# Moving layer-norm work from ScalarE to VectorE and more row gathers to ScalarE in a graph-network kernel

### What is the reference?

```python
def _L0_gnn_ref(node_feats, edge_vec, edge_length, senders, receivers, ...):
    rhat = edge_vec / (jnp.linalg.norm(edge_vec, axis=-1, keepdims=True) + 1e-12)
    Y1 = SQ3 * rhat
    emb = _radial_embedding(edge_length)                  # E x 8
    h = jax.nn.silu(emb @ mlp_w0 + mlp_b0)
    h = jax.nn.silu(h @ mlp_w1 + mlp_b1)
    w = (h @ mlp_w2 + mlp_b2).reshape(-1, 4, MUL)
    s = node_feats[:, :MUL]
    v = node_feats[:, MUL:].reshape(-1, MUL, 3)
    xs = s @ W_up0 / f32(MUL) ** 0.5
    xv = jnp.einsum('nmc,mk->nkc', v, W_up1) / f32(MUL) ** 0.5
    ss = xs[senders]
    vv = xv[senders]
    m0 = w[:, 0] * ss
    m1 = w[:, 1][:, :, None] * ss[:, :, None] * Y1[:, None, :]
    m2 = w[:, 2][:, :, None] * vv
    m3 = w[:, 3] * (jnp.einsum('emc,ec->em', vv, Y1) / SQ3)
    msg_s = segment_sum(concatenate([m0, m3], axis=1), receivers, num_nodes)
    msg_v = segment_sum(concatenate([m1, m2], axis=1), receivers, num_nodes)
    out_s = msg_s @ W_out0 / f32(2 * MUL) ** 0.5
    out_v = jnp.einsum('nmc,mk->nkc', msg_v, W_out1) / f32(2 * MUL) ** 0.5
    return concatenate([out_s, out_v.reshape(-1, 3 * MUL)], axis=1) / 16
x = _layernorm(x + _L0_gnn_ref(x, edge_attr_3, edge_weight, src, dst, ...), axis=-1)
```

### What does the change do?

VectorE normalises the chunks, right after their statistics, with one scalar_tensor_tensor for each row of a partition; ScalarE keeps only the stores at the end. ScalarE gathers ten tiles by row instead of five (1280 rows instead of 640): sixteen rows in each of the sixteen units of a loop body, eight ahead of the copies of the transposes and eight behind them, where before it was twelve or eight rows in thirteen of sixteen units, all behind them. GpSimd gathers five tiles less. `by_row` has a fourth buffer, the list of ScalarE's row numbers a tile of its own, and TensorE's loop begins 16 units later, with those units as straight code.

```diff
--- before.py
+++ after.py
@@ -51,8 +51,9 @@
 LAST = IN_LOOP + BODY * BODIES
 SP_UNITS = tuple(range(IN_LOOP + 5, UNITS, BODY // 2))
 SP_ROWS = 16
-ACT_UNITS = tuple(range(IN_LOOP + BODY - 1, LAST, BODY))
-ACT_ROWS = (12, 8, 12, 8, 12, 8, 12, 8, 12, 8, 12, 8, 8)
+ACT_UNITS = tuple(range(IN_LOOP + 11, UNITS, BODY // 2))
+ACT_ROWS = 16
+PE_LOOP = IN_LOOP + BODY
 STATS_AFTER = 4
 NORM_AFTER = STATS_AFTER + 1
 RATE = 3 / 4
...
         meet_too = sb("meet_too", [1, 3, TILES])
 
         sp_ids = meet[:, :, :].rearrange("p a t -> p (a t)").bitcast(I32)[:, 0:(len(SP_UNITS) - 2) * P].rearrange("p (t e) -> p t e", e=P)
-        act_ids = meet_too[:, :, :].rearrange("p a t -> p (a t)").bitcast(I32)[:, 0:len(ACT_UNITS) * P].rearrange("p (t e) -> p t e", e=P)
-        ID_LISTS = ((sp_ids, SP_UNITS[2:], G - 1, BODY // 2), (act_ids, ACT_UNITS, G - 2, BODY))
+        act_ids = sb("act_ids", [1, len(ACT_UNITS), P], I32)
+        ID_LISTS = ((sp_ids, SP_UNITS[2:], G - 1, BODY // 2), (act_ids[:, :, :], ACT_UNITS, G - 2, BODY // 2))
         piece_int = sb("piece_int", [1, UNITS], I32)
         pieces = sb("pieces", [1, UNITS])
         meet_unit = sb("meet_unit", [1, UNITS])
@@ -171,7 +172,7 @@
         basis_all = sb("basis_all", [P, TILES, NB])
 
         sender = sb("sender", [P, SRING, G, D])
-        by_row = sb("by_row", [P, 3, D])
+        by_row = sb("by_row", [P, 4, D])
         basis = sb("basis", [P, 2, G * NB])
         dst_now = sb("dst_now", [P, 2, G])
         basisT = sb("basisT", [G * NB, 2, P])
@@ -247,7 +248,7 @@
         pool_passed = sem("pool_passed")
         sp_passed = sem("sp_passed")
         gathered = [[sem(f"gathered{b}_{i}") for i in range(G)] for b in range(2)]
-        row_in = [sem(f"row_in{b}") for b in range(3)]
+        row_in = [sem(f"row_in{b}") for b in range(4)]
         basis_staged = sem("basis_staged")
         basisT_ps = sem("basisT_ps")
         senderT_ps = sem("senderT_ps")
@@ -341,7 +342,7 @@
             missing = 2 if v % 2 == SKIPPED // G and i == SKIPPED % G else 0
             return slot_done[v % 2][i], 16 * (v // 2 + 2 - missing)
 
-        LANES = ((SP_UNITS, G - 1, (0, 1)), (ACT_UNITS, G - 2, (2,)))
+        LANES = ((SP_UNITS, G - 1, (0, 1)), (ACT_UNITS, G - 2, (2, 3)))
 
         def row_slot(u, i):
 
@@ -361,8 +362,8 @@
 
         def fetched_in_body(j, k, i):
 
-            to, count_first = fetched(IN_LOOP + k, i)
-            count_next = fetched(IN_LOOP + BODY + k, i)[1]
+            to, count_first = fetched(PE_LOOP + k, i)
+            count_next = fetched(PE_LOOP + BODY + k, i)[1]
             return to, count_first + (count_next - count_first) * j
 
         def ids_of(u, i):
@@ -486,10 +487,9 @@
                 single_rows(sp, mybir.EngineType.SP, first, G - 1, ids, SP_ROWS * step, SP_ROWS)
 
             def pair(j, rows=None):
-                if not isinstance(j, int) or j < PAIRS - 1:
-                    for h, b, now in orders_of(j + 1):
-                        with sp.If(now):
-                            store(h, b)
+                for h, b, now in orders_of(j + 1):
+                    with sp.If(now):
+                        store(h, b)
                 if rows is not None:
                     rows_of(*rows)
                 for h, b, now in orders_of(j + NORM_AFTER):
@@ -671,7 +671,7 @@
                     pe.wait_ge(senderT_ready, u)
                 for i in range(G):
                     if j is not None:
-                        pe.wait_ge(*fetched_in_body(j, k - IN_LOOP, i))
+                        pe.wait_ge(*fetched_in_body(j, k - PE_LOOP, i))
                     elif G * u + i == SKIPPED:
                         pe.wait_ge(sender_cleared, 1)
                     else:
@@ -755,10 +755,10 @@
                     project_out(u - 1, k - 1)
 
             turn(0, 0)
-            for u in range(IN_LOOP):
+            for u in range(PE_LOOP):
                 unit(u, u)
-            with pe.Fori(0, BODIES) as j:
-                for k in range(IN_LOOP, IN_LOOP + BODY):
+            with pe.Fori(0, BODIES - 1) as j:
+                for k in range(PE_LOOP, PE_LOOP + BODY):
                     unit(BODY * j + k, k, j=j)
             for u in range(LAST, UNITS):
                 unit(u, u, following=u < UNITS - 1)
@@ -845,7 +845,7 @@
                 act.activation(hid0[:, k % 2, :], ps_hid[:, 0:2, :].rearrange("p q e -> p (q e)"), ACT.Silu,
                                bias=bias0[:, :]).then_inc(hid0_ready, 1)
 
-            def unit(u, k, tail=False, meanwhile=None, body=None):
+            def unit(u, k, tail=False, body=None):
 
                 b = k % 2
                 if not tail:
@@ -858,67 +858,49 @@
                                    bias=bias1[:, :]).then_inc(hid1_ready, 1)
                 if k >= 1:
                     sums_out(u - 1, k - 1, 1)
-                if meanwhile is not None:
-                    meanwhile()
+                if body is not None:
+                    rows_of(body, k - IN_LOOP, 0)
                 if not tail and not (isinstance(u, int) and u + 1 >= UNITS):
                     turned(u + 1, k + 1, stage_next=not isinstance(u, int) or u + 3 < UNITS)
-                if body is not None and k - IN_LOOP < len(ACT_ROWS):
-                    rows_of(body, k - IN_LOOP)
+                if body is not None:
+                    rows_of(body, k - IN_LOOP, 1)
                 if k >= 1:
                     msg_out(u - 1, k - 1)
 
-            def rows_of(j, step):
-
-                if step == 0:
-                    act.wait_ge(senderT_ps, ACT_UNITS[0] + BODY * j - BODY + 1)
+            def rows_of(j, step, part):
+
+                first, at = ACT_UNITS[2 * step // BODY], step % (BODY // 2)
+                if at == 0 and part == 0:
+                    act.wait_ge(senderT_ps, first + BODY * j - BODY + 1)
                     act.sem_inc(act_passed, 1)
-                ids = act_ids[:, bass.ds(len(ACT_UNITS) - 1 - j, 1), :].rearrange("p t e -> p (t e)")
-                single_rows(act, mybir.EngineType.Activation, ACT_UNITS[0], G - 2, ids, sum(ACT_ROWS[:step]), ACT_ROWS[step])
+                ids = act_ids[:, bass.ds(len(ACT_UNITS) - 1 - 2 * step // BODY - 2 * j, 1), :].rearrange("p t e -> p (t e)")
+                single_rows(act, mybir.EngineType.Activation, first, G - 2, ids,
+                            ACT_ROWS * at + ACT_ROWS // 2 * part, ACT_ROWS // 2)
 
             act.wait_ge(prepared, 3)
             act.wait_ge(act_pre, 2)
             act.sem_inc(stats_ready, 2)
             act.sem_inc(normed_ready, 4)
 
-            def normalise(h, b, part, rows=ROWS, store=False):
+            def store(h, b, rows=ROWS):
 
                 c = 2 * h + b
-                if part == 0:
-                    act.wait_ge(shift_ready, c + 1)
-                    act.wait_ge(stored[b], 16 * h + 16)
-                quarter = bass.ds(2 * (h % 2) + b, 1)
-                half = (rows + 1) // 2
-                for r in (range(half, rows) if part else range(half)):
-                    mm = act.activation(normed[:, b, r, :],
-                                        total[:, quarter, r, :].rearrange("p b d -> p (b d)"), ACT.Identity,
-                                        scale=rstd[:, b, r:r + 1], bias=shift[:, b, r:r + 1])
-                if part == 0:
-                    return
-                mm.then_inc(normed_ready, 1)
-                if not store:
-                    return
                 act.wait_ge(normed_ready, c + 5)
                 act.wait_ge(stored[1 - b], 16 * h + 16 + 16 * b)
+                act.sem_inc(act_passed, 1)
                 to = out[bass.ds(N - CHUNK - c * STEP, CHUNK) if rows == ROWS else slice(0, REST), :]
                 act.dma_start(to.rearrange("(p r) d -> p (r d)", p=P),
                               normed[:, b, 0:rows, :].rearrange("p r d -> p (r d)")).then_inc(stored[b], 16)
 
             def pair(j, k, body=None):
-                order = act.value_load(dense_orders[0:1, bass.ds(j, 1)], min_val=0, max_val=2 * CHUNKS - 2)
                 for part in range(2):
-                    def dense():
-                        for b in range(2):
-                            with act.If((order // 2 if b else order) % 2):
-                                normalise(order // 4, b, part)
-
-                    unit(2 * j + part, k + part, meanwhile=dense, body=body)
+                    unit(2 * j + part, k + part, body=body)
 
             stage(0, 0)
             stage(1, 1)
             turned(0, 0)
             for u in range(IN_LOOP):
                 unit(u, u)
-            act.wait_ge(tables, 1)
             act.wait_ge(ids_in, 16 * len(ID_LISTS))
             with act.Fori(0, BODIES) as j:
                 for m in range(BODY // 2):
@@ -926,18 +908,16 @@
             for j in range(LAST // 2, PAIRS):
                 pair(j, 2 * j)
             unit(UNITS, UNITS, tail=True)
-            done = act.value_load(done_count[0:1, 2:3], min_val=0, max_val=CHUNKS)
```

(37 more changed lines are left out.)

### What does the profiler show before the change?

How to read it: one execution, slowest core, us unless ns; L and a number is a source line. 1 busy time by engine, 2 the same in 40 slices (tenths; PEclk the granted TensorE clock), 3 DMA queues, 4 the chain that set the end, 5 groups by cost and what they waited for, 6 DMA issues and landing times.

```text
span 1592.1 us, 31405 instructions
## 1 busy us (share of the span) xinstructions
PE 878.8 (55%) x6210; PEld 824.3 (52%) x6210; DVE 694.9 (44%) x2916; ACT 535.7 (34%) x1416; POOL 976.1 (61%) x792
## 2 busy tenths in 40 slices
PE   1089447427717726843762761871673476188293
PEld 1079447417616725743752761771673375177293
DVE  1476225217415624632741751651462273165184
ACT  1334123115404503521530540540352153045063
POOL 7427766763574574676466566557457646556766
PEclk7579779758858967976985985886797598589597
DMA  4246446633324324333343342432442333235244
GB/s 136 67 126 131 98 104 139 169 52 61 75 68 88 69 76 86 49 91 75 48 101 62 69 98 45 90 69 74 86 71 70 74 65 80 58 67 136 46 66 85
DMA packets 86256, 132.20 MB, mean 83 GB/s; under 512 B 17948, under 2 KB 70575, under 8 KB 84773
## 3 DMA queue, kind: packets, MB, share of 16 engines
q0 software_dynamic: 68304, 50.25, 24.0%
q1 hardware_dynamic: 15786, 78.10, 14.4%
q10 hardware_dynamic: 1963, 1.71, 0.4%
HBM read 78.35 MB, written 77.24 MB: 98 GB/s over the span
## 4 chain that ended last, share of the span: by engine, by line
SPq 23%; issue 21%; another core or an unknown queue 19%; PE 15%; ACTq 10%; ACT 6%; DMA 2%; POOL 1%; DVE 1%; POOLq 0%; DVEq 0%
SPq L378 16%; ACTq L378 7%; PE ps_sum L723 4%; SPq L374 3%; PE ps_hid L694 2%; PE ps_wts L710 2%; SPq L476 2%; PE ps_msg L735 2%; POOL acc L603 1%; PE ps_up L703 1%; DMA acc<-msg,index 1%; ACT normed L892 1%; ACTq L374 1%; PE ps_dst L668 1%
## 5 line engine op out<-in xcount | busy, mean ns | idle before, releaser
L603 POOL DMA_INDIRECT acc<-msg,index x391 | 615.2, 1574 | 489.9 <-issue 375.9
L574 POOL DMA_INDIRECT sender<-in_x_dram,index x375 | 357.2, 953 | 114.3 <-issue 111.5
L723 PE MATMUL ps_sum<-same,mid 128*128 128x128 f32 x1568 | 251.3, 308 | 46.0 <-issue 45.3
L694 PE MATMUL ps_hid<-hid,mlp 128*128 128x256 f32 x196 | 80.8, 501 | 353.6 <-ACT hid L845 244.9
L723 PEld LDWEIGHTS ps_sum<-same,mid 128*128 128x128 f32 x1568 | 240.5, 224 | 52.2 <-issue 42.6
L694 PEld LDWEIGHTS ps_hid<-hid,mlp 128*128 128x128 f32 x196 | 35.8, 229 | 373.7 <-ACT hid L845 263.0
L1135 DVE TENSOR_TENSOR proj<-ps_up,vec_all 128x384 f32<-128x384 f32 x98 | 54.3, 554 | 382.5 <-remote 272.1
L1142 DVE TENSOR_TENSOR wts<-ps_wts,bias 128x512 f32<-128x512 f32 x98 | 67.6, 690 | 313.0 <-PE ps_wts L710 210.2
L703 PE MATMUL ps_up<-up,senderT 128*128 128x128 f32 x784 | 129.2, 314 | 132.3 <-issue 90.3
L830 ACT COPY msg<-ps_msg 128x128 f32<-128x128 f32 x98 | 26.0, 266 | 515.0 <-remote 250.9
L735 PE MATMUL ps_msg<-outw,sumT 128*128 128x64 f32 x1568 | 187.3, 272 | 3.2 <-issue 3.2
(11 more groups left out here) (144 smaller groups left out, 1043.0 us busy)
## 6 DMA issues: line engine op xcount, KB each, us to landing
acc<-in_x_dram SPq DMA_DIRECT2D x80, 312.5 KB
total<-acc SPq DMA_DIRECT2D x30, 832.0 KB
out_dram<-normed SPq DMA_DIRECT2D x29, 832.0 KB
by_row<-in_x_dram SPq DMA_DIRECT2D x1408, 0.5 KB
by_row<-in_x_dram ACTq DMA_DIRECT2D x640, 0.5 KB
acc<-msg,index POOLq DMA_INDIRECT x391
sender<-in_x_dram,index POOLq DMA_INDIRECT x375
out_dram<-normed ACTq DMA_DIRECT2D x1, 832.0 KB
```

What stands on the lines that cost most here:

```text
L574: pool.indirect_dma_start(sender[:, u % SRING, i, :], None, x, bass.IndirectOffsetOnAxis(ap=index[:, u, 0, i:i + 1], axis=0)).then_inc(fet ...
L603: pool.indirect_dma_start(acc, bass.IndirectOffsetOnAxis(ap=index[:, v, 1, i:i + 1], axis=0), msg[:, v % RING, i, :], None, compute_op=ALU.add
L694: pe.matmul(ps_hid[:, 2:4, :], mlp1[:, :], hid0[:, k % 2, :], start=True, stop=True).then_inc(hid1_ps, 1)
L723: mm = pe.matmul(ps_sum[r][:, i, h, :], mid[:, b, 2 * r + i, P * h:P * (h + 1)], same[:, b, 2 * r + i, :], start=True, stop=True)
```

### What were the times without the change?

| | |
|---|---|
| median of 3 executions | 1599.33 us (1578.77 to 1601.55) |
| profiled execution | 1593.89 us, span 1592.1 us |
| PE / PEld busy | 878.8 us (55%) / 824.3 us (52%) |
| DVE busy | 694.9 us (44%) |
| ACT busy | 535.7 us (34%) |
| POOL busy | 976.1 us (61%) |
| mean granted TensorE clock | 0.772 |
| scatters by GpSimd (L603) | 391, mean 1574 ns, 489.9 us idle before them |
| gathers by GpSimd (L574) | 375, mean 953 ns, 114.3 us idle before them |
| rows issued by SyncE / ScalarE (L378) | 1408 / 640 |

### Faster or slower?

The edit cost 5.5% of the run time.

The changed kernel took 1679.65 us (median of 10 executions, 1674.5 to 1687.06) against 1595.65 us for the kernel before (1578.77 to 1611.24). The ratio is 1.055, 95% interval 1.051 to 1.059: about 84 us slower.

The account below looks back on a forecast made before the run. A chain of engines was taken to bound it: GpSimd's scatters wait for messages that ScalarE issues behind its rows. 1599 + 75 (longer units) - 11 (gathers, end) = 1663 us; predicted 1660, range 1590 to 1725.

Parts of the forecast that it names:

- the end: Behind the last chunks at the kernel's end: a shorter chain was to give back about 5 us.
- The main cause: Scatter phases: GpSimd waits for ScalarE's message, issued behind its single-row transfers; a row costs 0.4 to 0.45 us.
- That the normalising had been hidden in part, and that eight early rows in its place are not: ScalarE's wait for TensorE's transposes: much of 157.4 us of normalising was hidden; eight rows replacing it cost about 3.5 us.
- The units by their old number of rows: Sixteen units of a body: six with twelve rows about 0, seven with eight +1.5, three with none +3.7; 21.6 us a body.
- The length of a unit after: Loop units of the changed kernel, message to message: estimated at 11.1 to 11.5 us each.
- The 20 us taken off for the lower clock: Scatter phases: TensorE at the lower clock hides some more of the rows, so 95 us of added time became 75.
- The gathers: GpSimd: five gathers less give back 5 x 1.25 = 6 us.
- VectorE: VectorE's extra normalising: 392 operations of about 0.2 us, 80 us, fitting mostly in its waits.
- The later loop of TensorE: TensorE's loop beginning later was to cost TensorE nothing.
- The way to the other side: At the lower clock early rows wholly hidden, former twelve-row units give 1.5 us each: about 1545 us; faster by over 2%, 0.12.

### Why was the prediction right, and where its terms were off?

The prediction was 1660 us, slower, within 1590 to 1725; the kernel took 1679.65 us. Its direction and its cause hold, and the time lies in the range. Of its terms some held, one (the end) brought nothing, and the scatter phases were put 20 us too low; two errors in the unit lengths cancelled by luck. Point by point:

- **The main cause: ScalarE's row issue on the path of the message.** In the scatter phases GpSimd waits for each unit's message (written by ScalarE, read by the scatter), and ScalarE issues its rows ahead of that message, in program order. The change doubles these rows, from 640 to 1280. With the new rows and the later loop but the normalising still on ScalarE, the kernel took 1766 us, 172 above the kernel before; with VectorE normalising and the old rows it took 1574 us, 21 below; with both 1680 us. Issuing only half of the rows, all else as changed, brought it to 1546 us. So the rows cost 106 us where VectorE normalises, and the moved normalising gives 21. The 1766 and 1546 us are of one execution each.
- **That the normalising had been hidden in part, and that eight early rows in its place are not.** This was the step on which the sign hung, and it held. Of 2.4 to 2.8 us of normalising in a unit about 1.3 were on the path: from ScalarE's last copy of sums to its copy of the transposed senders it took 3.4 and 3.0 us in the kernel before and 1.88 us with only the normalising moved. Eight early rows (those issued ahead of the copies of TensorE's transposes) stop ScalarE's compute for 3.84 us, while the transposed basis has been ready for about 3.5 us: in one unit of the changed kernel it was made at 632.0 us and copied at 635.47.
- **The units by their old number of rows.** The forecast was 0, +1.5 and +3.7 us for units that had twelve, eight and no rows. The mean distances of messages went from 13.12 to 13.22, from 10.99 to 12.81 and from 10.31 to 12.33 us: +0.1, +1.8 and +2.0. The first two held; the third was sized too large, since it took 7.4 us as the old distance of all units without rows, and several of them were longer. Over the 70 units in the loop with a distance below 30 us the measured steps give 86 us, the forecast ones 90.
- **The length of a unit after, put at 11.1 to 11.5 us, was too short, and luck made up for it.** It is 12.89 us in the mean, 11.9 in the units at full clock. The loading of the row numbers stands open at both places: eight rows with their numbers stop compute for 3.84 and 3.69 us, where 3.5 had been put for the early ones. The old lengths in the sum (11.37 us with twelve rows, 9.36 or 11.37 with eight, 7.4 with none) were below the means by nearly as much, so the differences came out about right.
- **The 20 us taken off for the lower clock.** The sum had 95 us and lowered it to 75, since TensorE at its lower clock would hide more of the rows. The scatter phases grew by 95.7 us; this is the term that was mis-sized, and it is about the size of the gap between forecast and measurement. By the granted clock of each of the 70 units, the lower clock does hide some: with eight old rows, units at full clock (0.95 or more) went from 9.25 to 11.89 us, the others from 11.69 to 13.18. But fewer units were at full clock, 16 instead of 29, and the others are the longer ones. Why more units ran at the lower clock was not tested.
- **The gathers.** Five less were to give 6 us; the gather phases became 8.7 us shorter in sum. Held.
- **The end.** 5 us were to come from a shorter chain behind the last chunks; from the last scatter to the end it was 10.6 us before and 10.9 after. This step failed: nothing came.
- **VectorE.** Its extra 392 operations were put at 80 us and took 105.7 us, 0.345 us each, and they are mostly off the path in the changed kernel: moved alone, the work made the kernel faster. They come onto it when ScalarE is quicker. With only the normalising moved the scatter phases shrank by 42 us, but the gather phases grew by 20, two of the three longer ones behind a wait of VectorE for a store, so that 21 us were left. With half of the rows VectorE waited 85.3 us for stores before it could normalise, and delayed the next unit; in the changed kernel it waits 6.4 us for them.
- **The later loop of TensorE** was put at nothing. Alone it gave 1598.45 against 1596.72 us, an interval of 0 to 1%. The fourth buffer and the own list of row numbers, which came with the new rows, are no cause either: the kernel with half of the rows has both, and it is 49 us faster than the kernel before.
- **The way to the other side**, early rows wholly hidden behind TensorE's transposes at the lower clock, did not come true: in the mean the units with twelve old rows became no shorter (13.12 to 13.22 us), and the others longer. It had a grain of truth in another form: early rows hide something. With all sixteen rows behind the copies of the transposes the kernel took 1926 us, as ScalarE then waited for TensorE 4.33 us in a unit instead of 0.72. Of these 3.6 us about 1.0 is what early rows hide and about 2.6 the lower clock, an estimate from three units of three kernels.

### What carries over to other kernels?

Issuing many small transfers is work of the engine that issues them, though it isn't counted as busy: at 0.38 us a row, 640 more rows outweighed 156 us of busy time taken off the same engine. Before work is moved off an engine or onto it, look at what ends the wait at that place: work that fills a wait for another engine is worth only the part that overruns it, and what replaces it must fit into the same wait. In this kernel two places for such work were still better than one (1680 against 1926 us), as the long stop in one place left TensorE idle for 5.63 us in a unit, and its clock was lower behind it. Work moved to another engine brings its waits with it: here VectorE took over the wait for the store, and it came onto the path as soon as the rest ran faster.

### What did the runs show of the hardware that was not expected?

**GpSimd's scatters are held up by VectorE's normalising.** With the normalising on VectorE a scatter took 1613 ns in the mean (changed kernel) and 1610 ns (normalising moved alone), without it 1574 ns (kernel before) and 1577 ns (rows alone). Single ones are much longer, as the timelines of VectorE and GpSimd of the changed kernel show:

```profile
664.24 3.50 DVE L1197 SCALAR_TENSOR_TENSOR normed<-total,rstd,shift 128x128 f32<-128x128 f32 x13 [0.35 <-DVE shift L1187]
...
688.44 3.50 DVE L1197 SCALAR_TENSOR_TENSOR normed<-total,rstd,shift 128x128 f32<-128x128 f32 x13 [0.34 <-DVE shift L1187]
```

```profile
666.30 2.87 POOL L603 DMA_INDIRECT acc<-msg,index  x1 [4.66 <-issue]
669.47 1.55 POOL L603 DMA_INDIRECT acc<-msg,index  x1 [0.30 <-issue]
...
690.98 2.39 POOL L603 DMA_INDIRECT acc<-msg,index  x1 [4.65 <-issue]
```

The normalising ends at 667.74 and 691.94, the scatters at 669.17 and 693.37, both 1.43 us later. The same 1.42 to 1.44 us lie between the end of the normalising and the end of a scatter at 23 of the 30 chunks; at the other seven no scatter was running when the normalising ended. This fits what the Trainium skill says in "SBUF — State Buffer", section "SBUF: two separate sides": VectorE and GpSimd share one pair of ports, which one of them holds for a whole instruction, and a VectorE operation with two inputs in SBUF keeps out a GpSimd operation that reads SBUF. The operation here has two such inputs, total and shift. With that rule the trace agrees only in part: a scatter that lay wholly within the thirteen operations was hardly held up (1.55 us at 556.52, while they ran from 554.68 to 558.18). No run here changed the inputs of the operation to test it. It costs 391 x 0.039 = 15 us of GpSimd's busy time, and little of the kernel's, as moving the normalising made the kernel faster.

**Rows are issued much more slowly while GpSimd gathers.** In the changed kernel's gather phase from 575.6 to 613.2 us, ScalarE's eight rows took 20.68 us, 2.6 us each, against 0.38 us in the scatter phase:

```profile
597.18 20.68 ACTq L379 DMA_DIRECT2D by_row<-in_x_dram  x8
```

SyncE was issuing rows in the same stretch. In this kernel the delay falls in a phase in which ScalarE waits anyway; what slows the issue was not tested.

**TensorE's clock was lower behind a long stop.** The eight matmuls of the sums took 1.05 us where TensorE had stood idle 1.30 us before that unit's matmuls, and 1.91 us where it had stood idle 5.63 us (all sixteen rows in one place). In between it was not the same each time: in the changed kernel they took 1.47 us behind an idle time of 3.00 us and 1.05 us behind one of 3.42. In the kernel with all rows in one place the granted clock over the span is 0.731 instead of 0.781, and 246 us were lost, where the exposed waits alone had been put at 40 to 120 us.
